# One place in the order moved for a projection, two gate floors, two gathers and a wait in a transformer block with experts

## Chip, cores and metric

The kernel runs on one core of one Trainium2 chip. The core's engines work side by side, each through its own row of instructions: TensorE (PE for its matmuls, PEld for its weight loads), VectorE (DVE), ScalarE (ACT), GpSimd (POOL) and SyncE (SP), which issues most of the DMAs. The metric is the device time of one execution in microseconds (us), lower is better. A figure for a kernel is the median of several runs.

## The reference

x has 2 batches of 1024 tokens of 512 features, in float32. Each batch has six rows of modulation, two for each scale, shift and gate:

```python
mod = (silu(c) @ wmod).reshape(2, 6, 1, 512)      # sa, ca, ga, sb, cb, gb
ga = (2 * (ga >= 0) - 1) * maximum(abs(ga), 0.25) # gb likewise
h = layernorm(x) * (1 + ca) + sa
q, k, v = elu(h @ Wq.T) + 1, elu(h @ Wk.T) + 1, h @ Wv.T   # 16 heads of 32
kv, z = k.T @ v, 1 / (q . sum(k) + 1e-6)                   # of each head, over the tokens
x = x + ga * ((q @ kv * z) @ Wo.T)
h = layernorm(x) * (1 + cb) + sb
logits = h / norm(h) @ router                              # 8 experts
combine = weights of the 2 largest of softmax(logits), made to sum to 1
x = x + gb * sum over e of combine[:, e] * (h @ Wa[e] @ Wb[e])   # rank 128
```

The attention is linear: kv and the sum of k are formed over all tokens of a batch before any of its tokens can use them. The gates ga and gb are "floored": their magnitude is raised to at least 0.25, their sign kept.

## The kernel before

The tokens are 16 tiles of 128, tiles 0 to 7 of batch 0 and 8 to 15 of batch 1. Each engine's program is written out by hand in the order in which it is to run; semaphores order one engine against another, and nothing is reordered by a scheduler. A name such as `q_parts` in a wait is the semaphore that the producing instruction counts up. An instruction that waits holds up everything behind it on its engine.

A projection of a tile is twelve matmuls of 512 columns: the float32 operands are split into a high and a low part, and three passes (high by high, high by low, low by high) of four chunks are added up in one bank of the accumulator memory (`project`, L1505). ScalarE makes the high part (`hT_hi`, L707) and VectorE the rest (`hT_lo`, L1024). h is turned by four transposes on TensorE ahead of that (`transpose_h`, L1490).

The phases, in order of time:

- **Tiles of batch 0** (`tile`). VectorE normalises h, TensorE projects it to k, v and q. The `gates` argument puts floors of gate rows into a tile on VectorE: four instructions over 512 columns for each row (`floor_gate`, L989 to L995). Tile 5 has that of ga for batch 0, tile 6 those of ga for batch 1 and of gb for batch 0. The gb floor of batch 1 stands alone between the rest of qz and the first step.
- **Seven steps** (`step(0)` to `step(6)`). Step i projects tile i + 9 to k, v and q, and in between carries tile i through attention (`attention`), the second norm and the router (`route`), as well as the transposes of qz of tile i + 1 (`transpose_qz`, L1616). qz is q times its normaliser z; m is kv times the output weights, made once for a batch (`make_m`, L1589). `step(6)` projects the last tile, 15.
- **The transition.** The last kv is masked (`mask_kv`, L1093), m of batch 1 is made, attention of tiles 7, 8 and 9 follows, and the first tiles of batch 1 go into the dense experts. VectorE adds the attention to x and takes its statistics (`add_attention` L1149, `norm_2`), GpSimd takes the inverse deviation (`inverse_std`, L523 and L525), VectorE forms h (L1019).
- **Dense steps** (`dense_step(10)` to `dense_step(15)`). Tokens of batch 1 go through all eight experts: up, times the combine weights (s), s turned by eight transposes (`transpose_s`, L1786), down, times gb (`gate_ffn`). Tokens of batch 0 go through the routed path: their rows of h were stored to DRAM, tables of slots were scattered by GpSimd (`scatter_rows`, L602), and 23 blocks of 128 rows, each of one expert, are gathered back. For a block SP loads its row numbers (`load_meta`, L446), GpSimd gathers the rows with an indirect DMA (`gather_block`, L613), TensorE turns them (L1662), ScalarE copies them and the expert's weights (L838, L853), TensorE takes them up (L1671) and down, VectorE splits the middle product (`upT_lo`, L1245) and gates the result (`y_blk`, L1252), GpSimd scatters it (L621). The table `SLOTS` says in which place of which dense step a block stands. Step 10 has the first two blocks.

SP's row in the stretch of the steps is: reload x for tiles 0 to 7 as their places come free, load wb (2 MB) behind the last q projection, reload x of tile 8, load wa again (`wa_f`, 2 MB) behind attention of tile 7, reload x of tiles 9 to 11, then the row numbers of the blocks. ScalarE splits wb into its high part in quarters (L828) soon after.

A q projection writes the bank `q_ps`; ScalarE reads it twice (`exp_q`, `relu_q`, L734, counted by `q_parts`), and VectorE puts the two together (`phi_q`, L1059). `make_m` waits for all q parts of its batch, since m uses that bank too.

## Time and profile before

| | before |
|---|---|
| time, median of 3 runs | 448.06 us (447.76 to 448.21) |
| time of the profiled execution | 448.48 us |
| its span, first to last instruction | 446.7 us |
| mean granted clock of TensorE | 0.985 of full speed |
| PE busy | 411.7 us (92%) |
| PEld busy | 329.7 us (74%) |
| DVE busy | 339.8 us (76%) |
| ACT busy | 161.8 us (36%) |
| POOL busy | 185.9 us (42%) |

The views used are the page of the profiled execution and answers of its trace. The chain of waits follows the execution back from its last instruction, at each step to what released it. The timeline lists instructions by their start; a bracket at a row's end gives the idle time of that engine just before it, and what ended it. "xN" is the number of instructions that a row groups, and its time is the time over all of them. The busy table of a stretch gives each engine's busy time in it and the granted clock of TensorE as a share of the upper of its two levels, 1.2 and 2.4 GHz.

### The profile page before, as it was taken

Reading aid. Unit: us, or ns where it says so; the run is one execution under the profiler, and the core shown is the slowest. Engines: PE = TensorE matmul, PEld = TensorE weight load, DVE = VectorE, ACT = ScalarE, POOL = GpSimd, SP = SyncE. Lnnn points to the kernel's source line nnn. Section 1 sums busy time; section 2 is a strip of 40 time slices with the busy share of each in tenths; the row PEclk is TensorE's granted clock in tenths of the full one; section 3 lists DMA queues with packets and bytes.
Section 4 is the critical chain, followed back from the end, with each engine's and each line's share of the span. In section 5 each row is a group of like instructions: output and inputs, shape, how many; then the busy total and the mean of one; then the engine's idle time right before and its main releaser. Section 6 shows DMA issues by size and latency. Waiting matters only on the chain.

```text
span 446.7 us, 6888 instructions
## 1 busy us (share of the span) xinstructions
PE 411.7 (92%) x2131; PEld 329.7 (74%) x2131; DVE 339.8 (76%) x738; ACT 161.8 (36%) x338; POOL 185.9 (42%) x225
## 2 busy tenths in 40 slices
PE   5999999899989999999995988969999999998996
PEld 2577777776868888788774776747877887886886
DVE  7777778887687999999978698845646647637796
ACT  1846554235313332433242251124344344442110
POOL 0044444323453664665640433163266276362211
PEclk9999999999989999999998899998999999999999
DMA  8999100000311032202367030023234245152933
GB/s 277 390 387 395 59 0 0 0 1 0 107 50 47 25 47 26 48 25 47 26 199 247 26 20 6 24 71 107 63 120 130 86 148 150 43 153 66 363 140 142
DMA packets 26225, 47.60 MB, mean 107 GB/s; under 512 B 6541, under 2 KB 6925, under 8 KB 26192
## 3 DMA queue, kind: packets, MB, share of 16 engines
q1 hardware_dynamic: 20848, 34.82, 25.0%
q0 software_dynamic: 4192, 10.26, 7.7%
q10 hardware_dynamic: 1152, 2.10, 1.2%
q8 instruction: 17, 0.28, 0.3%
q14 instruction: 16, 0.13, 0.1%
HBM read 36.51 MB, written 12.50 MB: 110 GB/s over the span
## 4 chain that ended last, share of the span: by engine, by line
PE 44%; DVE 27%; issue 10%; ACT 7%; POOL 6%; DMA 5%; ACTq 0%; POOLq 0%; SPq 0%; DVEq 0%
PE bank L1505 15%; DMA x_blk<-h_rows,meta_blk 5%; PE bank L1671 4%; PE bank L1739 2%; DVE bn L1000 2%; PE bank L1712 2%; PE bank L1713 2%; ACT hT_hi L707 2%; POOL var_eps L523 2%; PE bank L1662 2%; DVE h L1019 2%; DVE den L1130 2%; DVE q_ksum L1128 2%; PE bank L1484 2%; PE bank L1490 2%
## 5 line engine op out<-in xcount | busy, mean ns | idle before, releaser
L1505 PE MATMUL bank<-w_hi,hT_hi 128*128 128x512 f32 x192 | 57.6, 422 | 0.0
L523 POOL TENSOR_SCALAR var_eps<-mean_var 128x1 f32<-128x1 f32 x24 | 15.2, 632 | 96.5 <-DVE mean_var L1003 96.0
L1505 PE MATMUL bank<-w_lo,hT_hi 128*128 128x512 f32 x192 | 52.3, 394 | 0.1
L1505 PE MATMUL bank<-w_hi,hT_lo 128*128 128x512 f32 x192 | 51.8, 391 | 0.4 <-DVE hT_lo L1024 0.4
L1505 PEld LDWEIGHTS bank<-w_lo,hT_hi 128*128 128x128 f32 x192 | 36.5, 191 | 8.8 <-DVE w_lo L1028 0.5
L1505 PEld LDWEIGHTS bank<-w_hi,hT_lo 128*128 128x128 f32 x192 | 35.9, 188 | 8.9 <-DVE hT_lo L1024 1.1
L621 POOL DMA_INDIRECT parts<-y_blk,meta_blk x23 | 24.0, 1041 | 42.7 <-DVE y_blk L1252 39.1
L1505 PEld LDWEIGHTS bank<-w_hi,hT_hi 128*128 128x128 f32 x192 | 34.0, 192 | 6.8 <-issue 1.9
L544 POOL TENSOR_TENSOR k_acc<-k_acc,k_sb 128x512 f32<-128x512 f32 x14 | 24.3, 1734 | 24.4 <-DVE k_sb L1054 24.4
L1019 DVE SCALAR_TENSOR_TENSOR h<-h,rstd,mods 128x512 f32<-128x512 f32 x24 | 24.5, 1019 | 9.8 <-POOL rstd L525 9.4
L1245 DVE TENSOR_TENSOR upT_lo<-bank,upT_hi 128x128 fp32r<-128x128 f32 x23 | 6.7, 292 | 33.1 <-ACT upT_hi L843 32.9
L707 ACT ACTIVATE hT_hi<-bank 128x256 fp32r<-128x256 f32 x48 | 15.7, 377 | 38.7 <-PE bank L1505 27.2
L1712 PE MATMUL bank<-wa_hi,hT_hi 128*128 128x512 f32 x64 | 27.3, 426 | 0.0
L613 POOL DMA_INDIRECT x_blk<-h_rows,meta_blk x23 | 23.8, 1037 | 5.9 <-issue 5.1
L1024 DVE TENSOR_TENSOR hT_lo<-bank,hT_hi 128x512 fp32r<-128x512 f32 x24 | 16.5, 687 | 12.5 <-ACT hT_hi L707 12.4
L1671 PE MATMUL bank<-xT_blk,wa_blk 128*128 128x128 f32 x184 | 25.3, 282 | 0.3 <-DVE upT_lo L1245 0.2
L1713 PE MATMUL bank<-wa_lo,hT_hi 128*128 128x512 f32 x64 | 25.1, 393 | 0.0
L1671 PEld LDWEIGHTS bank<-xT_blk,wa_blk 128*128 128x128 f32 x184 | 23.2, 198 | 0.9 <-issue 0.9
L838 ACT ACTIVATE xT_blk<-bank 128x512 f32<-128x512 f32 x23 | 13.6, 592 | 28.0 <-PE bank L1662 28.0
L602 POOL DMA_INDIRECT slots<-meta,slot x16 | 19.8, 1238 | 7.7 <-issue 4.3
L1490 PE MATMUL bank<-ident,h 128*128 128x128 f32 x96 | 15.3, 283 | 8.3 <-DVE h L1019 8.3
L1490 PEld LDWEIGHTS bank<-ident,h 128*128 128x128 f32 x96 | 11.4, 143 | 14.4 <-DVE h L1019 6.5
(225 smaller groups left out, 1010.9 us busy)
## 6 DMA issues: line engine op xcount, KB each, us to landing
xq<-x SPq DMA_DIRECT2D x18, 256.0 KB, 4.1
wmod_raw<-wmod SPq DMA_DIRECT2D x4, 1024.0 KB, 15.1
part<-parts SPq DMA_DIRECT2D x16, 256.0 KB, 5.9
out<-xq SPq DMA_DIRECT2D x15, 256.0 KB, 2.5
wmod_raw<-wmod SPq DMA_DIRECT2D x4, 512.0 KB, 5.3
wo_f<-wo SPq DMA_DIRECT2D x2, 1024.0 KB, 11.3
wa_raw<-wa SPq DMA_DIRECT2D x1, 2048.0 KB, 17.3
xq<-x SPq DMA_DIRECT2D x1, 2048.0 KB, 19.9
```

The lines of the kernel that those rows point to most:

```text
L523: nc.gpsimd.tensor_scalar(var_eps[:], mean_var[:, 1:2], LN_EPS, None, ALU.add).then_inc(var_ready, 1)
L544: nc.gpsimd.tensor_tensor(k_acc[:], k_acc[:], k_sb[:], ALU.add).then_inc(k_added, 1)
L602: nc.gpsimd.indirect_dma_start(out=slots[:, :], out_offset=bass.IndirectOffsetOnAxis(ap=slot[:, n % ROWS, k:k + 1], axis=0), in_=meta[:, n ...
L613: nc.gpsimd.indirect_dma_start(out=x_blk[:, s % XBLK, :], out_offset=None, in_=h_rows[:, :], in_offset=bass.IndirectOffsetOnAxis(ap=meta_b ...
L621: nc.gpsimd.indirect_dma_start(out=parts[:, :], out_offset=bass.IndirectOffsetOnAxis(ap=meta_blk[:, s, 0:1].bitcast(U32), axis=0), in_=y_b ...
L707: nc.scalar.activation(hT_hi[:, cols(g, C // 2)], hT_ps[:, cols(g, C // 2)], ACT.Copy).then_inc(hT_hi_ready, 1)
L1019: nc.vector.scalar_tensor_tensor(out=h[:], in0=h[:], scalar=rstd[:, 0:1], in1=shift, op0=ALU.mult, op1=ALU.add).then_inc(h_ready, 1)
L1490: last = nc.tensor.transpose(hT_ps[:, cols(k)], h[:, cols(k)], ident[:])
L1505: last = mm(dst, part[:, cols(k)], w_of(k), start=(part is hi and w_of is w_hi_of and k == 0), stop=(part is passes[2][0] and w_of is pass ...
L1671: last = mm(up_ps, wa_blk[:, s % WBLK, cols(k)], xT_blk[s % 2][:, cols(k)], start=(k == 0), stop=(k == KC - 1))
L1712: mm(all_up_ps[j][:], hT_hi[:, cols(k)], wa_hi[:, k, cols(j, C)], start=(k == 0), stop=False)
L1713: mm(all_up_ps[j][:], hT_hi[:, cols(k)], wa_lo[:, k, cols(j, C)], start=False, stop=False)
```

## The change

Five edits of order:

1. The q projection of tile 15 leaves `step(6)`. It writes another bank, that of one of the attention results (`attn_ps[0]`), waits for the sum of attention that last read it (`x1_ready`), and stands behind `transpose_qz` of tile 9 and ahead of the turn of the first dense h. ScalarE's two readings of it move behind `split_qz` of tile 9. `make_m(1)` then waits for 15 q parts, and the first s transposes wait for all 16.
2. SP reloads x of tiles 8 and 9 ahead of the loads of wb and of wa. wb still waits for the last q projection.
3. The floor of gb for batch 0 leaves tile 6 and stands in `dense_step(10)` behind `gate_ffn`; the floor of gb for batch 1 leaves the place ahead of the steps and stands ahead of `add_attention` of tile 9.
4. In `dense_step(10)` GpSimd issues the gathers of the blocks 0 and 1 ahead of `inverse_std`; that of block 2 stays behind it.
5. The s transposes wait for the gated result of a block (`y_ready`) at the fifth of the eight, which is the first that writes the second bank.

```diff
+        last_q_ps = attn_ps[0]
...
             for n in range(TB):
                 reload_x(n)
+            reload_x(TB)
+            reload_x(TB + 1)
             sp.wait_ge(q_mm, NT)
             sp.dma_start(wb_raw[:], wb.rearrange("e r c -> r e c")).then_inc(wb_in, 16)
-            reload_x(TB)
             sp.wait_ge(attn_mm, TG)
             sp.dma_start(wa_f[:], chunked(wa)).then_inc(wa_in, 16)
-            reload_x(TB + 1)
...
+                if i == TG + 2:
+                    for s in range(2):
+                        gather_block(s)
                 if i + 1 < NT:
                     inverse_std(dense(i + 1))
                 if i == TG + 2:
-                    for s in range(3):
-                        gather_block(s)
+                    gather_block(2)
...
             split_qz(TG + 1)
+            phi_parts_q(NT - 1)
             split_hT(dense(TG))
...
-            tile(TB - 2, 0, gates=(1, 2))
+            tile(TB - 2, 0, gates=(1,))
...
                 gate_ffn(i - 1)
+                if i == TG + 2:
+                    floor_gate_row(3, GB, 0)
...
             rest_of_qz(0)
-            floor_gate_row(3)
...
             find_slots(TG - 2)
+            floor_gate_row(2, GB, 1)
             add_attention(TG + 1)
...
-                project_h(Q, q_ps, w_lo_ready=(w_lo_ready, 3) if first else None).then_inc(q_mm, 1)
+                dst = q_ps
+                if isinstance(i, int) and i == NT - 1:
+                    dst = last_q_ps
+                    pe.wait_ge(x1_ready, TG)
+                project_h(Q, dst, w_lo_ready=(w_lo_ready, 3) if first else None).then_inc(q_mm, 1)
...
-                pe.wait_ge(q_parts, (b + 1) * TB)
+                pe.wait_ge(q_parts, (b + 1) * TB - b)
...
                 if i == TG:
+                    pe.wait_ge(q_parts, NT)
                     pe.wait_ge(h2T_ready, TG)
...
-                    wait(pe, y_ready, BLOCKS if done == BLOCKS else done - 1)
                 for e in range(E):
+                    if e == EPB and done:
+                        wait(pe, y_ready, BLOCKS if done == BLOCKS else done - 1)
...
             transpose_qz(TG + 1, (qzT_lo_ready, TG + 1))
+            times_q(NT - 1)
             pe.wait_ge(qzT_lo_ready, TG + 2)
             transpose_h(dense(TG))
```

TensorE, in `step(6)`, before: L1579 is the sum of k, the L1505 rows are the q projection of tile 15, L1633 turns the rows h of tile 6.

```order
L1579 MATMUL bank<-k_acc,ones 128x512 [waits k_parts,k_added]
L1505 MATMUL bank<-w_hi,hT_hi 128x512 [waits q_parts]
L1505 MATMUL bank<-w_hi,hT_hi 128x512 x3
L1505 MATMUL bank<-w_lo,hT_hi 128x512 x4
L1505 MATMUL bank<-w_hi,hT_lo 128x512 x4
L1633 MATMUL bank<-ident,rows_70 128x128 [waits qzT_lo_ready,h2T_ready,h2_ready]
L1633 MATMUL bank<-ident,rows_70 128x128 x3
```

TensorE, in the transition, after (the lines stand some 7 to 11 higher): L1627 turns qz of tile 9, the L1512 rows are the same projection, L1497 turns h of tile 8.

```order
L1627 MATMUL bank<-ident,qz 128x128 [waits qzT_lo_ready,qz_ready]
L1627 MATMUL bank<-ident,qz 128x128 x3
L1512 MATMUL bank<-w_hi,hT_hi 128x512 [waits x1_ready,q_parts]
L1512 MATMUL bank<-w_hi,hT_hi 128x512 x3
L1512 MATMUL bank<-w_lo,hT_hi 128x512 x4
L1512 MATMUL bank<-w_hi,hT_lo 128x512 x4
L1497 MATMUL bank<-ident,h 128x128 [waits h_ready,qzT_lo_ready]
L1497 MATMUL bank<-ident,h 128x128 x3
```

The twelve matmuls moved past the turn of h of tile 6, kv and the router, m of batch 1 and attention of the tiles 7 and 8, and now come directly ahead of the turn of the first dense h.

VectorE, in the transition, before: L1201 and L1203 end the slots of tile 6, L1149 adds the attention of tile 9 to x, L1000 and L1003 are its statistics, L1167 begins the choice of experts of tile 7.

```order
L1201 TENSOR_REDUCE slot_f<-picked 128x2
L1203 CAST slot<-slot_f 128x2
L1149 TENSOR_TENSOR xq<-xq,bank 128x512
L1000 BN_STATS bn_145<-xq 128x6
L1003 BN_AGGR mean_var<-bn_145 128x2
L1167 TENSOR_SCALAR logits<-bank,inv_norm 128x8
```

VectorE, the same place, after:

```order
L1206 TENSOR_REDUCE slot_f<-picked 128x2
L1208 CAST slot<-slot_f 128x2
L995 TENSOR_SCALAR gate_sign<-mods 128x512
L997 TENSOR_SCALAR gate_sign<-gate_sign 128x512
L999 TENSOR_TENSOR mods<-mods,gate_sign 128x512
L1001 SCALAR_TENSOR_TENSOR mods<-mods,gate_sign 128x512
L1154 TENSOR_TENSOR xq<-xq,bank 128x512
L1006 BN_STATS bn_145<-xq 128x6
L1009 BN_AGGR mean_var<-bn_145 128x2
L1172 TENSOR_SCALAR logits<-bank,inv_norm 128x8
```

The four rows of a floor (L995 to L1001) now stand between the slots of tile 6 and the sum of attention of tile 9.

GpSimd, at the start of `dense_step(10)`, before: L523 and L525 are the inverse deviation for the dense h of tile 11, the L613 rows are the gathers of the blocks 0 to 2.

```order
L523 TENSOR_SCALAR var_eps<-mean_var 128x1 [waits h_ready,stats_ready]
L525 TENSOR_TENSOR rstd<-var_eps,minus_half 128x1 [waits var_ready]
L613 DMA x_blk<-h_rows,meta_blk 128x512 [waits h_stored2,meta_in0,h_stored1,h_stored0]
L613 DMA x_blk<-h_rows,meta_blk 128x512 [waits meta_in1]
L613 DMA x_blk<-h_rows,meta_blk 128x512 [waits meta_in2]
```

GpSimd, the same place, after:

```order
L614 DMA x_blk<-h_rows,meta_blk 128x512 [waits h_stored2,meta_in0,h_stored1,h_stored0]
L614 DMA x_blk<-h_rows,meta_blk 128x512 [waits meta_in1]
L524 TENSOR_SCALAR var_eps<-mean_var 128x1 [waits h_ready,stats_ready]
L526 TENSOR_TENSOR rstd<-var_eps,minus_half 128x1 [waits var_ready]
L614 DMA x_blk<-h_rows,meta_blk 128x512 [waits meta_in2]
```

Two gathers moved past the inverse deviation, which now waits behind them.

## Rows read from the trace of the kernel before

**Rows 1.** Page, part 4: shares of the chain that ended last, by engine.

```profile
PE 44%; DVE 27%; issue 10%; ACT 7%; POOL 6%; DMA 5%; ACTq 0%; POOLq 0%; SPq 0%; DVEq 0%
```

**Rows 2.** Chain of waits: start us, us, what; three times twelve matmuls.

```profile
127.27 4.05 PE bank L1505 x12
...
223.64 2.77 PE bank L1505 x12
...
245.08 4.82 PE bank L1505 x12
```

**Rows 3.** Busy by stretch: window, us, engines' busy (instructions); PEclk, DMA share, GB/s.

```profile
92.30:94.70 2.40, 2.40 (x17) 2.10 (x15) 2.24 (x4) 1.64 (x4) 0.00 (x0) 1.00 0.00 0
126.30:128.80 2.50, 2.49 (x9) 2.10 (x10) 2.46 (x3) 0.60 (x1) 1.72 (x1) 0.54 0.38 105
243.84:251.60 7.76, 7.61 (x27) 6.28 (x28) 5.15 (x16) 2.59 (x7) 1.28 (x2) 0.64 0.10 36
295.90:299.20 3.30, 0.01 (x1) 0.00 (x0) 0.69 (x1) 1.98 (x4) 2.69 (x3) 1.00 0.40 94
```

**Rows 4.** Timeline, TensorE, tile 6: start, us, engine, line, out<-in [idle <-releaser].

```profile
95.45 1.19 PE L1505 MATMUL bank<-w_hi,hT_lo 128*128 128x512 f32 x4 [0.38 <-DVE hT_lo L1024]
...
99.58 0.66 PE L1490 MATMUL bank<-ident,h 128*128 128x128 f32 x4 [0.19 <-DVE h L1019]
```

**Rows 5.** Timeline ahead of and in the first step, all engines.

```profile
119.31 0.63 ACT L734 ACTIVATE relu_q<-bank 128x512 f32<-128x512 f32 x1
...
122.07 0.69 DVE L1059 SCALAR_TENSOR_TENSOR xq<-exp_q,relu_q 128x512 f32<-128x512 f32 x1
...
126.31 0.96 PE L1616 MATMUL bank<-ident,qz 128*128 128x128 f32 x4 [2.15 <-DVE qz L1138]
...
134.61 0.66 ACT L707 ACTIVATE hT_hi<-bank 128x256 fp32r<-128x256 f32 x2 [0.71 <-PE bank L1505]
```

**Rows 6.** Timeline around the last q projection and the first dense tile.

```profile
227.78 0.69 DVE L1093 TENSOR_TENSOR kv_sb<-bank,head_mask 128x512 f32<-128x512 f32 x1 [2.03 <-PE bank L1556]
...
243.09 0.75 DVE L1019 SCALAR_TENSOR_TENSOR h<-h,rstd,mods 128x512 f32<-128x512 f32 x1
...
243.99 1.09 PE L1490 MATMUL bank<-ident,h 128*128 128x128 f32 x4 [3.55 <-DVE h L1019]
...
253.07 0.23 DVE L1167 TENSOR_SCALAR logits<-bank,inv_norm 128x8 f32<-128x8 f32 x1 [1.50 <-PE bank L1641]
...
259.21 1.91 ACT L828 ACTIVATE wb_hi<-wb_raw 128x2048 fp32r<-128x2048 f32 x1
```

**Rows 7.** DMA issues: line, queue, kind, count, KB each, median us to landing.

```profile
wb_raw<-wb SPq DMA_DIRECT2D x1, 2048.0 KB, 10.6
...
meta_blk<-slots SPq DMA_DIRECT2D x23, 2.0 KB, 1.6
```

**Rows 8.** Timeline: the longest indirect DMA, then the first gathered blocks.

```profile
212.43 2.81 POOL L602 DMA_INDIRECT slots<-meta,slot  x1 [0.18 <-issue]
...
289.01 6.38 SPq L446 DMA_DIRECT2D meta_blk<-slots  x6
...
293.59 0.79 POOL L523 TENSOR_SCALAR var_eps<-mean_var 128x1 f32<-128x1 f32 x1 [11.62 <-DVE mean_var L1003]
...
295.30 1.57 POOL L613 DMA_INDIRECT x_blk<-h_rows,meta_blk  x1 [0.26 <-issue]
...
296.84 1.28 ACT L853 ACTIVATE wa_blk<-wa_f 128x512 f32 x2 [0.19 <-issue]
...
299.93 0.60 ACT L838 ACTIVATE xT_blk<-bank 128x512 f32<-128x512 f32 x1 [1.81 <-PE bank L1662]
...
301.02 1.11 PE L1662 MATMUL bank<-ident,x_blk 128*128 128x128 f32 x4 [1.14 <-DMA x_blk<-h_rows,meta_blk]
```

**Rows 9.** Timeline, TensorE: qz in a dense step, s in the last block step.

```profile
344.29 0.66 PE L1616 MATMUL bank<-ident,qz 128*128 128x128 f32 x4 [0.15 <-DVE qz L1138]
...
407.24 1.06 PE L1786 MATMUL bank<-ident,s_sb 128*128 128x128 f32 x8 [0.94 <-DVE y_blk L1252]
```

More of the change, by code:

```diff
@@ L732, in phi_parts_q @@
                 wait(act, q_ready, i)
-                nc.scalar.activation(exp_q[:], q_ps[:], ACT.Exp)
-                nc.scalar.activation(relu_q[:], q_ps[:], ACT.Relu).then_inc(q_parts, 1)
+                bank = last_q_ps if isinstance(i, int) and i == NT - 1 else q_ps
+                nc.scalar.activation(exp_q[:], bank[:], ACT.Exp)
+                nc.scalar.activation(relu_q[:], bank[:], ACT.Relu).then_inc(q_parts, 1)
             def split_mod(d, b):
@@ L881, in step @@
                 copy_h2T(i)
-                phi_parts_q(t)
+                if t < NT - 1:
+                    phi_parts_q(t)
             def dense_step(i):
@@ L1066, in gate_wo, with floor_gate_row @@
                                         ALU.mult).then_inc(wo_gated, 1)
-            def floor_gate_row(gate):
-                n, e = GA + gate // B, gate % B
+            def floor_gate_row(g, n, e):
                 dve.wait_ge(mod_ready, B * (n + 1))
-                floor_gate(gate, n, e)
+                floor_gate(g, n, e)
             def tile(i, b, d=None, row=None, gates=(), wo=None):
@@ L1080, in tile @@
                     mod_sums(d, row, range(B))
-                for gate in gates:
-                    floor_gate_row(gate)
+                for e in gates:
+                    floor_gate_row(e, GA, e)
                 if wo is not None:
@@ L1799, in step @@
                     transpose_h(t + 1)
+                    times_q(t)
                 else:
                     sum_k(1)
-                times_q(t)
                 transpose_h2(i)
```

## The prediction

> **What bounds the kernel now.** I read the chain of waits first: its shares by engine are PE 44%, DVE 27%, "issue" 10% [rows 1]. So the end is set by TensorE and VectorE in turn, and an instruction on either counts only where the other engine stands still for it. The second view was the timeline of the stretches that the change touches, for the brackets that name an idle time and its releaser. They show TensorE standing still 0.38 and 0.19 us around the first moved floor [rows 4], 2.15 us after the second [rows 5], 3.55 us ahead of the first dense h [rows 6], 1.14 us for a second gathered block, following a longer wait for the first [rows 8], and 0.94 us ahead of a group of s transposes [rows 9]. The third view was busy time by stretch with the granted clock: after the idle 2.15 us the clock is 0.54 on average in the next 2.5 us, that is near the lower level, 1.2 GHz; after the idle 3.55 us it is 0.64 over 7.8 us [rows 3]. The chain has the price: twelve 512-column matmuls take 2.77 us at the upper level, 4.05 and 4.82 us behind those two idle times [rows 2].
>
> **A, the floor taken out of tile 6.** Four VectorE instructions, 2.24 us busy in 92.3 to 94.7 [rows 3]. TensorE waited only 0.38 us for the hT_lo behind them and 0.19 us for the next h [rows 4]. Without them both waits go, 0.57 us; the tile is otherwise full TensorE work that hides the remaining 1.7 us. Bounds 0 to 0.6.
>
> **B, the floor taken out ahead of the first step.** phi_q starts at 122.07 behind the floor; what it needs, relu_q, ends at 119.31+0.63 = 119.94 [rows 5]. So VectorE gains 2.1 us, and qz comes 2.1 us earlier, which removes TensorE's 2.15 us. With no such idle time the twelve matmuls behind take 2.77 in place of 4.05, 1.28 more, so TensorE gains 3.4. The step then meets ScalarE's hT_hi at 134.61: TensorE released it, but ScalarE itself was ready only at 134.61-0.71 = 133.90, behind the square of rows that VectorE feeds [rows 5]. That moves by 2.1 to 131.8. Gain 134.61-131.8 = 2.8 us, from which the steps start. Bounds 2.1 (clock not won) and 3.4.
>
> **C, the last q projection.** Its twelve matmuls (2.77) leave the place ahead of transpose_h2, add_kv and route. VectorE stood idle 2.03 us before mask_kv, which waits for add_kv [rows 6]; it can come forward by that and no more, so everything to h moves by 2.0. h, which ended at 243.09+0.75, ends at 241.8. TensorE's 3.55 us ahead of it now take the projection, and 0.8 us of idle time stay. I take the upper clock there: attention(9) then runs from 242.4 to 245.2, where it ended at 245.08+4.82 = 249.9. The added wait for x1 is for the sum of attention(7), which precedes attention(8) and so is long done; queued behind it is that h transpose, for which VectorE's hT_lo waits. The added wait of the s transposes for the q parts is met when the projection's relu ends, near 242.5, and those transposes follow choose(7). On ScalarE the exp and relu of the projection stand ahead of hT_hi and end before the transposes do.
>
> But a floor now stands in VectorE's row ahead of add_attention(9). VectorE was busy 5.15 us between 243.84 and 251.60, where add_attention and its statistics end [rows 3]. From 241.8 that work and the floor's 2.3 (2.24 busy, its gaps closed) take it to 249.3; choose(7) started at 253.07 [rows 6]. Gain 3.7. TensorE's side, 3.2 us from attention(9)'s end to choose(7), would be ready at 248.4, so 0.9 of the floor is exposed. Bounds: 2.6 if TensorE stays at the lower level (250.5), 4.7 if the floor is free.
>
> SP now issues x for tiles 8 and 9 ahead of wb; wb waits for the projection and is issued near 241.2, with wa_f behind. Its measured 10.6 us [rows 7] bring it to 251.8. ScalarE's first split of wb, 259.21 before [rows 6], comes at 255.5: 3.7 us in hand, price nothing; wa_f is wanted only by the blocks, 40 us later. x of tiles 8 and 9 now has no 2 MB load ahead of it, so it comes sooner.
>
> **D, two gathers ahead of inverse_std.** The meta rows are issued from 289.01 and take 1.6 us [rows 7, 8]; the first gather starts near 290.9 rather than 295.30. By its 1.57 us, and 1.3 for the second with its 0.3 us gap, GpSimd is free near 293.8, 0.2 late for the inverse_std of 293.59. TensorE has its first block at once; the next transposes wait for ScalarE, which in its order does square, two wa copies (until 296.84+1.28 = 298.12, plus the 0.2) and one xT copy of 0.60 [rows 8]: 298.9. They started at 301.02. Gain 2.1, TensorE still idle over 2 us there and at the lower clock as before. The floor of GB row 0 lies behind gate_ffn in VectorE's empty stretch (0.69 us busy of 295.9 to 299.2, [rows 3]); it ends near 299, and upT_lo, the next in the row, needs matmuls that start after 298.9. Cost nothing, up to 2.3 if that cover went. Bounds for D: 0.9 (GpSimd 1.2 late) and 3.7 (clock kept: about 1.6 more).
>
> **E, the split wait of the s transposes.** Four of eight run without y_blk, 0.4 us. At three of four steps TensorE soon waits for qz anyway (0.15 at 344.29, [rows 9]), so nothing is won; at the last, idle 0.94 us at 407.24, it is full until the end. Gain 0.4, bounds 0 and 1.6.
>
> **Sum.** 0.57+2.8+3.7+2.1+0.4 = 9.6. The profiled execution took 448.48 us, a span of 446.7 and 1.8 around it, 0.4 above the median 448.06. 448.48-9.6 = 438.9; by the median, **438.5 us**. All lower bounds together give 5.6 and 442.5, all upper ones 14.0 and 434.1.
>
> **Rivals.**
> 1. *The steps pace themselves.* If the seven steps of batch 1 were held by something not moved, A and B would be given back: 448.06-6.2 = 441.9. For it: TensorE hardly stands still there. Against: the chain runs through VectorE in each step, and each step's start depends on the last. 0.10.
> 2. *The gathers hold GpSimd.* An indirect DMA on GpSimd has taken 2.81 us (212.43, [rows 8]) against 1.57 here. Two such from 290.9, with the gap, end at 296.8; inverse_std is 3.2 late, D becomes -0.9 and the time 441.5. Against: only the longest took that. 0.12. The Trainium skill, "SBUF — State Buffer", section "SBUF: two separate sides", says that GpSimd cannot write its DMA descriptors while VectorE holds the port pair they share; by that rule moving gathers into VectorE's busy stretch is a loss, and the sum would be this rival's. The section "Who interferes with whom" adds that a VectorE instruction with one SBUF input does not contend; most of VectorE's large ones there read a bank, so I keep it a rival.
> 3. *The clock is not won back.* B at 2.1, C at 2.6: 440.3. For it: 0.8 us of idle time stay, beside another idle stretch ahead of attention(8). 0.15.
> 4. *wb comes late: slower.* ScalarE's first split stops everything behind it in its order. The price is the landing less 255.5. It eats all 9.6 us if the load takes over 24 us from its issue; at 28 us the time is 452. Against: 10.6 measured. 0.03.
>
> My forecast has 0.58; 0.02 is for gains that cancel. The range holds the time 8 times in 10 from 436.0 (D with its clock, C's floor half hidden) to 442.5 (all lower bounds, rivals 1 and 2). Faster by over 0.2%, about what a measurement can tell from no change: 0.94; within: 0.03; slower: 0.03.
>
> **What would show it.** The twelve q matmuls sit between the qz transposes and the dense h transposes, with attention(9) near 2.8 us (C). TensorE's 2.15 us are gone, no low clock follows (B). gate_sign runs right ahead of add_attention(9), which then waits for no TensorE. The first two gathers start before var_eps, and transposes of block 1 follow an xT copy, not a DMA (D). I am wrong if wb_hi waits for a DMA, if var_eps starts over 1 us behind its statistics, or if the seven steps do not start some 3 us earlier.

## Result, and the profile after

The changed kernel took 435.83 us (median of 4 runs, 435.45 to 436.27), the kernel before beside it 448.1 us (four runs, 447.76 to 448.21): a ratio of 0.9728, 95% interval 0.9711 to 0.9745. The forecast was 438.5 us, with a range from 436.0 to 442.5; the time lies 0.17 us below it. The profiled execution of after took 436.27 us.

The page of after: the span; busy time by engine; the shares of the chain that ended last.

```profile
span 434.4 us, 6883 instructions
PE 406.6 (94%) x2131; PEld 326.1 (75%) x2131; DVE 340.6 (78%) x738; ACT 161.5 (37%) x338; POOL 185.8 (43%) x225
...
PE 44%; DVE 28%; issue 11%; ACT 7%; POOL 5%; DMA 4%; ACTq 0%; SPq 0%; POOLq 0%; DVEq 0%
```

TensorE is busy 5.1 us less than before for the same 2131 matmuls. Most of that is time at the lower clock: the mean granted clock went from 0.985 to 0.996, and 0.011 of 440 us is 4.8 us. The other 7 us are idle time that went. The chain has nearly the same make-up as in [rows 1]: no engine took over.

The starts of the same instruction in both traces give the ledger. The second column is start before less start after, less the 0.17 us by which after was ahead already at the first turn of h (14.88 and 14.71).

| point (start before, start after) | ahead by | gained in this part | forecast |
|---|---|---|---|
| first turn of h behind tile 6's successor (113.52, 112.26) | 1.09 | A: 1.09 | 0.57 |
| turn of h in the second step (145.92, 141.87) | 3.88 | B: 2.79 | 2.8 |
| turn of qz in the later steps (188.14, 183.66) | 4.31 | 0.4, in no part of the sum | 0 |
| first s transposes (260.32, 252.90) | 7.25 | C: 2.9 | 3.7 |
| turn of qz in step 10's successor (310.93, 300.08) | 10.68 | D: 3.4 | 2.1 |
| turn of qz one step later (344.29, 332.32) | 11.80 | 1.1, in no part of the sum | 0 |
| last s transposes (436.32, 424.03) | 12.12 | E and the rest: 0.3 | 0.4 |

The rows of after at those places follow, from the timeline (start, duration, engine, line; lines stand some 7 to 11 higher than before). For A and B, TensorE around the place of the first floor and at the first turn of qz of the steps, and ScalarE's hT_hi in the first step; they answer to [rows 4, 5]:

```profile
93.85 1.07 PE L1512 MATMUL bank<-w_lo,hT_hi 128*128 128x512 f32 x4
94.76 1.07 PE L1512 MATMUL bank<-w_hi,hT_lo 128*128 128x512 f32 x4
...
98.39 0.60 PE L1497 MATMUL bank<-ident,h 128*128 128x128 f32 x4
...
123.03 0.66 PE L1627 MATMUL bank<-ident,qz 128*128 128x128 f32 x4
...
130.54 0.64 ACT L710 ACTIVATE hT_hi<-bank 128x256 fp32r<-128x256 f32 x2
```

None of them waits for anything now. For C, the transition: TensorE's moved projection, the turn of the first dense h and the dense logits; the floor's first and last instruction and the choice of tile 7 on VectorE; they answer to [rows 6]. In a fence of its own the busy time from the end of the router's matmuls on (us; PE, PEld, DVE, ACT, POOL; granted clock, DMA share, GB/s):

```profile
233.57 1.17 PE L1512 MATMUL bank<-w_hi,hT_hi 128*128 128x512 f32 x4
237.37 0.63 PE L1497 MATMUL bank<-ident,h 128*128 128x128 f32 x4 [0.80 <-DVE h L1025]
240.87 0.42 DVE L995 TENSOR_SCALAR gate_sign<-mods 128x512 f32<-128x512 f32 x1
...
242.51 0.69 DVE L1001 SCALAR_TENSOR_TENSOR mods<-mods,gate_sign 128x512 f32<-128x512 f32 x1
...
244.90 0.23 DVE L1172 TENSOR_SCALAR logits<-bank,inv_norm 128x8 f32<-128x8 f32 x1
...
245.28 0.27 PE L1738 MATMUL bank<-hT_hi,router 128*16 128x128 f32 x1 [1.44 <-DVE logits L1172]
```

```profile
243.84:248.34 4.50, 3.06 (x14) 2.21 (x14) 3.99 (x17) 1.09 (x4) 2.95 (x5) 0.65 1.04 419
```

TensorE's wait of 3.55 us is down to 0.80, as forecast. But it now waits 1.44 us for the logits that stand behind the floor on VectorE (0.47 us before), and the clock behind that wait is low. For D, GpSimd's two gathers and the inverse deviation, the turns of blocks 0 and 1, and the floor's last instruction beside GpSimd's add; they answer to [rows 8]. Behind them the busy time of that stretch, as above:

```profile
284.06 1.10 POOL L614 DMA_INDIRECT x_blk<-h_rows,meta_blk  x1 [9.50 <-DMA meta_blk<-slots]
285.47 0.96 POOL L614 DMA_INDIRECT x_blk<-h_rows,meta_blk  x1 [0.30 <-issue]
286.50 0.47 POOL L524 TENSOR_SCALAR var_eps<-mean_var 128x1 f32<-128x1 f32 x1
...
288.38 0.60 PE L1673 MATMUL bank<-ident,x_blk 128*128 128x128 f32 x4
...
290.48 1.43 POOL L636 TENSOR_TENSOR xq<-xq,ffn 128x512 f32<-128x512 f32 x1
...
290.82 1.64 DVE L1001 SCALAR_TENSOR_TENSOR mods<-mods,gate_sign 128x512 f32<-128x512 f32 x1
...
291.41 0.63 PE L1673 MATMUL bank<-ident,x_blk 128*128 128x128 f32 x4 [2.43 <-ACT xT_blk L842]
```

```profile
288.40:293.40 5.00, 2.57 (x21) 2.11 (x19) 3.98 (x7) 3.34 (x7) 4.26 (x5) 1.00 0.28 61
```

The turn of block 1 waits for ScalarE's xT, no longer for a DMA, and the clock stayed at its upper level behind 2.43 us of idle time.

### The profile page after: what moved, and what is told of

The parts are those of the page before. It is cut to its first block, busy times and chain, and to the rows that moved or that the text cites. A ratio compares the mean times of both kernels' runs of the same rounds, so it can differ in the third digit from the quotient of the medians.

```text
span 434.4 us, 6883 instructions
## 1 busy us (share of the span) xinstructions
PE 406.6 (94%) x2131; PEld 326.1 (75%) x2131; DVE 340.6 (78%) x738; ACT 161.5 (37%) x338; POOL 185.8 (43%) x225
## 4 chain that ended last, share of the span: by engine, by line
PE 44%; DVE 28%; issue 11%; ACT 7%; POOL 5%; DMA 4%; ACTq 0%; SPq 0%; POOLq 0%; DVEq 0%
PE bank L1512 13%; PE bank L1682 4%; PE bank L1750 3%; DMA x_blk<-h_rows,meta_blk 3%; PE bank L1723 3%; PE bank L1724 2%; DVE bn L1006 2%; DVE den L1135 2%; ACT hT_hi L710 2%; DVE h L1025 2%; DVE q_ksum L1133 2%; PE bank L1673 2%; DVE xq L1154 2%; PE bank L1759 2%; PE bank L1760 2%
## 5 line engine op out<-in xcount | busy, mean ns | idle before, releaser
L1512 PE MATMUL bank<-w_hi,hT_hi 128*128 128x512 f32 x192 | 56.4, 415 | 0.0
L1512 PE MATMUL bank<-w_lo,hT_hi 128*128 128x512 f32 x192 | 51.8, 391 | 0.1
L1512 PE MATMUL bank<-w_hi,hT_lo 128*128 128x512 f32 x192 | 51.7, 391 | 0.0
L1512 PEld LDWEIGHTS bank<-w_lo,hT_hi 128*128 128x128 f32 x192 | 36.0, 188 | 8.6 <-DVE w_lo L1034 0.5
L1512 PEld LDWEIGHTS bank<-w_hi,hT_lo 128*128 128x128 f32 x192 | 36.0, 188 | 8.2 <-DVE hT_lo L1030 0.3
L1512 PEld LDWEIGHTS bank<-w_hi,hT_hi 128*128 128x128 f32 x192 | 33.4, 189 | 6.1 <-issue 1.4
L1682 PEld LDWEIGHTS bank<-xT_blk,wa_blk 128*128 128x128 f32 x184 | 22.3, 192 | 1.0 <-issue 1.0
L725 ACT ACTIVATE exp_k<-bank 128x512 f32<-128x512 f32 x16 | 9.6, 598 | 31.8 <-PE bank L1512 29.5
L987 DVE SCALAR_TENSOR_TENSOR mod_acc<-wmod_raw,silu_c,mod_acc 128x512 f32<-128x512 f32 x30 | 20.7, 746 | 0.4
```

Source lines behind the costliest of these rows:

```text
L987: last = nc.vector.scalar_tensor_tensor(out=acc[:], in0=wmod_raw[:, n, k, :], scalar=silu_c[:, k, b:b + 1], in1=acc[:], op0=ALU.mult, op1= ...
L1512: last = mm(dst, part[:, cols(k)], w_of(k), start=(part is hi and w_of is w_hi_of and k == 0), stop=(part is passes[2][0] and w_of is pass ...
L1682: last = mm(up_ps, wa_blk[:, s % WBLK, cols(k)], xT_blk[s % 2][:, cols(k)], start=(k == 0), stop=(k == KC - 1))
```

## Experiments

Eleven runs in three sets, each set on one chip with its own runs of the kernel before. That kernel varied more in them than beside the first measurement: 446.9 us (445.37 to 448.24), 446.87 (445.49 to 450.11) and 445.93 (445.37 to 448.08). Ratios are against the runs of the same set; the finer readings are from the profiles. The diffs show the lines that matter.

**The floor out of tile 6, alone.**

```diff
-            tile(TB - 2, 0, gates=(1, 2))
+            tile(TB - 2, 0, gates=(1,))
...
                 gate_ffn(i - 1)
+                if i == TG + 2:
+                    floor_gate_row(3, GB, 0)
```

> The kernel before, with only the floor of gb for batch 0 taken out of tile 6 and put behind gate_ffn in dense_step(10). Theory 1, the sum as predicted: TensorE's idle time in the brackets goes, 0.38+0.19 = 0.57 us, so 447.5. Theory 2, from the starts of neighbouring groups in the two traces (a group that waits starts 0.54 and 0.35 us late, and the ones behind it lose another 0.2): 1.1 us, so 447.0. In the profile the hT_hi of tile 8 (103.09 before) starts at 102.5 by theory 1, at 102.0 by theory 2. The gap of 0.32 us on VectorE ahead of k_sb at 172.8 in the trace of before, with no releaser, stays where it is if it belongs to the step, and goes or moves if it belongs to the place of the code in VectorE's program (then up to 0.4 us more).

446.0 us, ratio 0.9975 (0.9956 to 0.9994). The timeline of TensorE, to be laid beside [rows 4]:

```profile
94.11 1.07 PE L1506 MATMUL bank<-w_lo,hT_hi 128*128 128x512 f32 x4
95.01 1.07 PE L1506 MATMUL bank<-w_hi,hT_lo 128*128 128x512 f32 x4
95.92 1.07 PE L1506 MATMUL bank<-w_hi,hT_hi 128*128 128x512 f32 x4
...
98.64 0.60 PE L1491 MATMUL bank<-ident,h 128*128 128x128 f32 x4
```

The group ahead of that of hT_lo, in the trace of before:

```profile
94.00 1.07 PE L1505 MATMUL bank<-w_lo,hT_hi 128*128 128x512 f32 x4
```

Here a group of four starts 0.90 us behind the last, though a group shows 1.07 us: groups overlap. So a wait costs what the start-to-start distance shows over 0.90, not what its bracket shows. Before, the group of hT_lo started at 95.45 and the one ahead of it at 94.00, 1.45 us apart: a loss of 0.55 with a bracket of 0.38. The turn of h comes 0.94 us earlier than before though this execution began 0.17 later: 1.1 us, theory 2. VectorE's gap of 0.32 us in the fourth step went too, without any edit near it: from the turn of qz at 172.64 to that at 188.14 is 15.50 us before, 15.12 here. The gap, before, and the same instruction in this run:

```profile
172.83 0.69 DVE L1054 SCALAR_TENSOR_TENSOR k_sb<-exp_k,relu_k 128x512 f32<-128x512 f32 x1 [0.32 <-issue]
```

```profile
171.47 0.69 DVE L1054 SCALAR_TENSOR_TENSOR k_sb<-exp_k,relu_k 128x512 f32<-128x512 f32 x1
```

**The floor out from ahead of the steps, alone.**

```diff
             rest_of_qz(0)
-            floor_gate_row(3)
...
             find_slots(TG - 2)
+            floor_gate_row(3)
             add_attention(TG + 1)
```

> The kernel before, with only the floor of gb for batch 1 taken from ahead of the first step and put ahead of add_attention of tile 9, where VectorE of the kernel before is idle for 1.90 us and then 1.50 us ahead of the choice of tile 7: there it costs nothing. Theory as predicted: the steps start 2.8 us earlier, limited by ScalarE's square, and no step gives it back: 445.3. If the gap of 0.32 us on VectorE at 172.8 goes too: 444.9. Rival 1 of the prediction, the steps pace themselves: 448. In the profile hT_hi of the first step (134.61 before) starts at 131.8, and TensorE's clock is 1.00 behind it.

443.56 us, ratio 0.9934 (0.991 to 0.9957). hT_hi of the first step on ScalarE, and the dense logits on TensorE:

```profile
131.57 0.64 ACT L707 ACTIVATE hT_hi<-bank 128x256 fp32r<-128x256 f32 x2
...
248.40 0.22 PE L1727 MATMUL bank<-hT_hi,router 128*16 128x128 f32 x1 [1.46 <-DVE logits L1167]
```

134.61 less 131.57, less the 0.15 us by which this execution was ahead, is 2.9 us: B as worked out against this trace of before, and no step gives it back, so rival 1 is out. The expectation that the floor is free at its new place was wrong: TensorE waits 1.46 us for the logits here too. The medians of the set differ by 3.3 us, near the 2.8 of B and the 0.4 of VectorE's gap, which went here as well.

**The last q projection and the reloads, alone.** Edits 1 and 2 of the change on the kernel before, without edits 3 to 5; two of the places are shown.

```diff
+            reload_x(TB)
+            reload_x(TB + 1)
             sp.wait_ge(q_mm, NT)
...
             transpose_qz(TG + 1, (qzT_lo_ready, TG + 1))
+            times_q(NT - 1)
             pe.wait_ge(qzT_lo_ready, TG + 2)
```

> The kernel before, with only the last q projection moved (with its bank, waits, ScalarE's readings) and SP's reloads ahead of wb; both floors stay where they were, so none stands ahead of add_attention of tile 9. Theory F (the trace of after lost 0.97 us to the exposed floor and 0.75 us to the lower clock that TensorE's 1.44 us of idle time ahead of the dense logits brought): without the floor the gain at the s transposes of tile 8 is 2.95+1.0+0.75 = 4.7 us, so 443.4. Rival (the transition itself gives only the 2.95 us that after showed): 445.1. By theory F TensorE's idle time ahead of the dense logits is near 0.5 us, as before, and the granted clock behind it is 1.00.

443.18 us, ratio 0.992 (0.9895 to 0.9945). The dense logits, and the clock around them:

```profile
247.51 0.22 PE L1735 MATMUL bank<-hT_hi,router 128*16 128x128 f32 x1 [0.47 <-DVE logits L1171]
```

```profile
244.00:250.00 6.00, 5.53 (x36) 4.54 (x35) 4.33 (x16) 1.71 (x6) 2.97 (x5) 1.00 1.00 386
```

No floor, a wait of 0.47 us, the upper clock throughout. Against the trace of before the turn of qz in the steps is 1.22 us ahead (142.28 and 141.06) and the first s transposes 5.94 (260.32 and 254.38): 4.7 us from these edits, theory F to the tenth, and the forecast's upper bound for C. Some of the 4.7 is the low clock of that one execution of before: against the trace of its repeat (below) the same distance is 3.8 us, and the medians of the set differ by 3.7, between theory F and its rival. The 0.9 us ahead in the steps beside the early begin of 0.3 are not this edit's: TensorE waits its 2.14 us there as before, but the clock stayed up (below).

**The gathers, alone.** Edit 4 on the kernel before.

```diff
+                if i == TG + 2:
+                    for s in range(2):
+                        gather_block(s)
                 if i + 1 < NT:
                     inverse_std(dense(i + 1))
                 if i == TG + 2:
-                    for s in range(3):
-                        gather_block(s)
+                    gather_block(2)
```

> The kernel before, with only the two gathers moved ahead of inverse_std in dense_step(10). As predicted (TensorE at the lower clock behind its idle time): the transposes of block 1 come 2.1 us earlier and the gain stays 2.1, so 446.0. Theory K (in after TensorE's single wait of 2.43 us was followed by the upper clock, where before 3.33 and 1.14 us were followed by the lower one): 2.2 at the transposes and 1.2 more by the clock, 3.4, so 444.7. Theory L, the gather of block 6 (5.67 us to landing in the trace of before, 4 or less in that of after) lands early because of this edit: 0.9 more, so 443.8; if its landing is chance or belongs to another edit, not. In the profile: starts of the transposes of block 1, the granted clock of the 5 us behind, and that landing.

443.55 us, ratio 0.9916 (0.9889 to 0.9943).

```profile
298.61 0.63 PE L1664 MATMUL bank<-ident,x_blk 128*128 128x128 f32 x4 [2.47 <-ACT xT_blk L840]
300.02 0.63 PE L1664 MATMUL bank<-ident,x_blk 128*128 128x128 f32 x4
```

```profile
294.00:299.00 5.00, 2.53 (x16) 2.00 (x15) 1.59 (x3) 2.47 (x5) 3.99 (x7) 1.00 0.50 131
```

The turn of block 1 comes 2.4 us earlier than before (301.02), that of block 2 3.6 (303.64). At the step's begin 0.2 was there already; 2.2 came at block 1, near the 2.1 forecast, and 1.2 behind it with the clock: theory K, in this execution. From the turn of block 5 to that of block 6 it took 6.70 us in the trace of before, 6.00 here, 5.85 in the two kernels with a floor moved alone, 6.60 with the projection moved alone: theory L, that block 6 lands early because of this edit, is out.

**The floor ahead of add_attention(9) cut in two.** floor_gate_1 holds its first two instructions, floor_gate_2 the other two.

```diff
-            floor_gate_row(2, GB, 1)
+            floor_gate_1(2, GB, 1)
             add_attention(TG + 1)
...
             scale_up(TG + 1)
+            floor_gate_2(2, GB, 1)
             add_attention(TG + 2)
```

> The changed kernel, with the floor of gb for batch 1 cut in two: its first two instructions (0.9 us) stay ahead of add_attention of tile 9, where the trace of after leaves VectorE about 1.4 us before the router's matmuls end; the last two (1.4 us) go ahead of add_attention of tile 10, where VectorE of after is idle for 1.31 us. Theory F: the 0.97 us of the floor that TensorE waited for go, and with them the lower clock behind TensorE's 1.44 us of idle time (0.75 us): 1.7 us less than after, near 434.1. Rival, the clock falls there in any case: 0.9 less, 434.9. Rival, the second half shows: h of tile 10 comes late, and TensorE's wait of 0.81 us for it grows by over 0.5: no gain. In the profile: idle time of TensorE ahead of the dense logits (1.44 in after, 0.5 expected), the clock behind it, and the wait for h of tile 10.

435.81 us, ratio 0.9741 (0.9708 to 0.9774). The dense logits on TensorE; then the clock behind three waits: for the logits, for h of tile 10 and wb's low part, for xT of block 0.

```profile
244.60 0.22 PE L1754 MATMUL bank<-hT_hi,router 128*16 128x128 f32 x1 [0.47 <-DVE logits L1187]
```

```profile
244.13:248.63 4.50, 4.03 (x24) 3.21 (x24) 4.05 (x21) 1.25 (x5) 3.81 (x6) 1.00 1.04 416
268.86:274.00 5.14, 4.74 (x17) 3.72 (x18) 4.63 (x9) 1.47 (x4) 3.08 (x3) 0.67 0.00 0
291.07:294.10 3.03, 3.03 (x15) 3.03 (x16) 1.08 (x1) 0.79 (x2) 2.56 (x3) 0.50 0.09 15
```

The wait is 0.47 us and the clock behind it 1.00: the first s transposes start 1.44 us before those of after, in an execution that began 0.34 later, 1.8 us and theory F. Then the clock fell at two waits of the same length as in after, where it had stayed up, and took 1.1 and 1.2 us back. So the wait and the clock behind it are shown to be the floor's; the gain of this version in time is not shown here.

**The wait of the s transposes, undone.** Edit 5 taken out of the changed kernel.

```diff
+                    wait(pe, y_ready, BLOCKS if done == BLOCKS else done - 1)
                 for e in range(E):
-                    if e == EPB and done:
-                        wait(pe, y_ready, BLOCKS if done == BLOCKS else done - 1)
```

> The changed kernel, with the s transposes waiting for the gated block ahead of all eight again. As predicted: 0.4 us slower than after, all of it at the last step. By the two traces, 0.3: the s transposes come 0.5 us earlier in each of steps 10 to 12, and TensorE gives that back at the wait for qz (0.64 us in after, 0.15 before); at the last step it keeps 0.3. So 436.1 to 436.2; that is less than the spread of runs, and the profile decides: with the edit undone the wait for qz in steps 11 and 12 should be 0.15 again and their starts unchanged against their block's. It is also one more execution of the gathers moved ahead (does the clock stay at 1.00 behind TensorE's wait of 2.4 us?) and of block 6's landing.

436.72 us, ratio 0.9765 (0.9731 to 0.9798). Step 10 and step 13:

```profile
296.44 1.06 PE L1798 MATMUL bank<-ident,s_sb 128*128 128x128 f32 x8 [0.50 <-DVE y_blk L1257]
299.98 0.66 PE L1627 MATMUL bank<-ident,qz 128*128 128x128 f32 x4 [0.15 <-DVE qz L1143]
...
395.56 1.07 PE L1798 MATMUL bank<-ident,s_sb 128*128 128x128 f32 x8 [0.94 <-DVE y_blk L1257]
```

In step 10 the turn of qz starts within 0.1 us of after's 300.08, with or without the edit: the 0.50 us go over into the wait for qz. At the last step the turn of h behind comes at 411.46 against 410.85; 0.2 of the difference was there before that step. So E is 0.4, all at the end, as forecast. The time could not have shown it: the spread of these runs is 435.5 to 437.37.

**The reloads back in their old place.** Edit 2 taken out of the changed kernel.

```diff
-            reload_x(TB)
-            reload_x(TB + 1)
             sp.wait_ge(q_mm, NT)
             sp.dma_start(wb_raw[:], wb.rearrange("e r c -> r e c")).then_inc(wb_in, 16)
+            reload_x(TB)
             sp.wait_ge(attn_mm, TG)
             sp.dma_start(wa_f[:], chunked(wa)).then_inc(wa_in, 16)
+            reload_x(TB + 1)
```

> The changed kernel, with SP's reloads of x for tiles 8 and 9 behind the loads of wb and of wa again, as before. Theory as predicted: x of these tiles is wanted late, and nothing waits for it: same as after, 435.8, and the only sign is when wb lands. Rival (the reload belongs to the gain): with wb issued only behind the late q projection, x of tile 8 comes behind 2 MB, the sum of attention and x for tile 8 waits, and the time is 1 us or more longer.

450.75 us, ratio 1.0082 (1.0053 to 1.0111): slower than the kernel before. SP's row, the sum for tile 8 on VectorE and the turn of its h:

```profile
236.61 0.38 SPq L456 DMA_DIRECT2D wb_raw<-wb  x1
237.08 0.53 SPq L429 DMA_DIRECT2D xq<-x  x1
...
246.89 0.69 DVE L1154 TENSOR_TENSOR xq<-xq,bank 128x512 f32<-128x512 f32 x1 [14.03 <-DMA xq<-x]
...
250.84 1.09 PE L1497 MATMUL bank<-ident,h 128*128 128x128 f32 x4 [14.26 <-DVE h L1025]
```

x of tile 8 is wanted near 233, not late; behind wb, which waits for the moved projection, it is issued at 237.08 and has its 2 MB ahead of it. My expectation was wrong by 15 us. The forecast had the reloads come sooner and put nothing on it. In truth edit 1 hangs on edit 2: with the late projection and the old place of the reloads, TensorE waits 14.26 us for h in place of 0.80, more than all five edits gain.

**A candidate: the cut floor, and the first xT of the blocks ahead of the square.**

```diff
-                if s == 0:
-                    copy_wa(0)
-                    copy_wa(1)
-                    copy_xT(0)
                 if s + 1 < BLOCKS:
                     copy_xT(s + 1)
...
+                if i == TG + 2:
+                    copy_wa(0)
+                    copy_wa(1)
+                    copy_xT(0)
                 if i + 1 < NT:
                     square_sum(i + 1)
```

The diff is ScalarE's row: the first copies leave the first block's place and stand ahead of the square in dense_step(10). The floor of gb for batch 0 is cut too, its first half between statistics and h of tile 11.

> A candidate beyond the change: split_floor, and in dense_step(10) ScalarE copies the experts' weights and the first xT of the blocks ahead of the square of h, not behind it; the floor of gb for batch 0 is cut in two there, its first half in VectorE's wait for rstd (0.86 us in after). In after TensorE waits 2.43 us for that xT, which stands behind square and 1.29 us of weight copies. xT can start when the first transposes end, 0.1 to 0.2 us behind them, so near 289.1 in place of 290.68: 1.5 us less than split_floor, near 432.6. Rival: the first copy of weights or the square then delays something else (GpSimd's inverse norm, the logits), and less than 0.7 comes. Rival: the second half of the floor, then only just ahead of upT_lo, shows.

434.33 us, ratio 0.9705 (0.9672 to 0.9738).

```profile
289.48 0.63 PE L1690 MATMUL bank<-ident,x_blk 128*128 128x128 f32 x4 [0.78 <-ACT xT_blk L842]
291.64 0.66 PE L1690 MATMUL bank<-ident,x_blk 128*128 128x128 f32 x4 [0.64 <-DMA x_blk<-h_rows,meta_blk]
```

The wait for xT is 0.78 us in place of 2.4; 0.64 us for the gather of block 2 come up behind it. Against the floor cut alone that is 1.5 us less in the median of the same set, as expected; the 432.6 us expected rested on 434.1 for the floor cut alone, which took 435.81.

**Three repeats.** The kernel before, the changed kernel and the candidate once more, on one chip.

> The kernel before once more, unchanged, for a second look at two things that its profile showed once. Theory chance: the landing of block 6's gather (5.67 us in the first profile; later than 5 in one of eight profiles since, that of the last q projection moved alone) and the clock behind TensorE's idle 2.15 us ahead of the first step (lower in three of four profiles that have that wait) differ from execution to execution; then either may come out otherwise here, each worth 0.8 to 0.9 us. Theory fixed: both are as in the first profile. VectorE's gap of 0.32 us ahead of k_sb in the fourth step stays, since the code is the same.

One run, 445.74 us. The clock behind the first step's wait of 2.15 us, and behind the waits for the first blocks:

```profile
126.14:128.64 2.50, 2.50 (x13) 2.15 (x14) 2.46 (x3) 0.60 (x1) 1.73 (x1) 1.00 0.41 105
...
299.16:301.66 2.50, 2.50 (x12) 2.50 (x13) 0.00 (x0) 0.60 (x1) 2.02 (x3) 0.50 0.17 49
```

The same code, the same wait, and another clock behind it than in [rows 3]; and 5.99 us from block 5 to block 6 against 6.70. VectorE's gap of 0.32 us is there again. Theory chance holds for the first two. The gap goes with the code: it stands in the four profiles with both floors ahead of it in VectorE's row, and in none of the nine with one or both taken away. Why it stands there stays open.

> The changed kernel once more, against the kernel before on one chip and beside the candidate. Ratio 0.973 to 0.977: the first runs gave 0.9728 where the kernel before stood at 448.1, and this kernel before has since stood at 446.9. In the profile: TensorE waits 1.44 us ahead of the dense logits, and the clock behind it is lower again if that wait decides it, or not if it is chance (then 0.75 us less); behind the wait of 2.4 us for xT of block 0 the clock was 1.00 in three of five profiles with that wait (1.2 us).

436.85 us, ratio 0.9783 (0.9757 to 0.9808), a little outside what was expected: the kernel before ran at 445.93 beside it. The clock behind the 1.44 us, and behind the wait for xT:

```profile
245.73:250.23 4.50, 4.50 (x19) 3.29 (x20) 3.97 (x22) 1.40 (x5) 3.85 (x5) 0.62 1.03 421
291.92:294.42 2.50, 2.16 (x17) 1.90 (x18) 1.35 (x2) 1.17 (x3) 2.02 (x3) 1.00 0.01 3
```

> The candidate (floor of gb for batch 1 cut in two, first xT of the blocks ahead of the square) once more, beside the changed kernel on one chip. By the two profiles 2.0 us less than after; by the medians of different jobs 1.5. If its gain is only the clock's chance, the difference is under 0.5.

433.56 us, ratio 0.9714 (0.9688 to 0.974). 3.3 us under the changed kernel on the same chip, and the ranges don't touch (433.06 to 434.15, 436.56 to 437.38): the candidate beats both kernels, by more than the 1.5 to 2.0 expected. Between the two profiles 1.75 us of it come in the transition (the floor's wait and the clock behind it), and 1.62 at step 10, where the clock behind the wait for xT was up in both. Of its five runs four had a mean granted clock of 1.000, where the changed kernel's had 0.995 or 0.996; in the set before that held for one of the candidate's six. How much of that comes from the shorter waits and how much is chance is not shown.

## Why the prediction missed

The direction held, and so did the paths by which A, B, D and E were to gain. What failed is the size of A, the clock in C and in D, and a sum that left two things out; 9.6 us was 2.7 short of the first measurement. By the ledger that is 0.5 for A, 0.4 for the gap, -0.8 for C, 1.3 for D, 1.1 one step later, -0.1 for E, and 0.2 of the begin. The steps, as the prediction put them:

- **A, failed in size.** "TensorE waited only 0.38 us ... and 0.19": 0.57 us forecast, 1.1 measured, also alone. The brackets were added up, though groups overlap by 0.16 us and lose another 0.1 to start again; the bounds, 0 to 0.6, came from the brackets too.
- **B, right against the trace it was read from.** 2.8 forecast, 2.79 in the change and 2.9 alone, with ScalarE's square as the limit. What was wrong is how sure it took the low clock: of five profiles with that wait of 2.15 us the clock behind it stayed up in two, and where it did, in the repeat of before, B is 2.0, just under its lower bound.
- **C, failed after its last row.** Its working ends at choose(7), 3.7 us earlier; the trace has 253.07 and 244.90, that is 8.17, of which 4.3 came from the steps and 0.17 from the start: 3.7. But the 0.9 us of floor that the text called exposed made TensorE wait 1.44 us in place of 0.47, and the text, which had priced the clock behind the old waits of B and C, did not price that behind the new one. It took 0.8 more: 2.9. Without the floor the step is 4.7, and 3.8 against the repeat of before.
- **D, failed in its clock.** The turn of block 1 was to come 2.1 us earlier and came 2.2 earlier, behind an xT copy and no DMA. "At the lower clock as before" did not hold: 1.2 us more, which is the largest single miss. In six profiles with the gathers ahead and xT behind the square, the clock stayed up in four; with the gathers behind, in none of five. Why it falls in some and not in others stays open.
- **E, right**, 0.4 at the last step and nothing elsewhere.
- **Not in the sum.** 0.4 us for a gap in VectorE's row that goes where code ahead of it is taken away, and 0.9 us of step 11 that is the late landing of one gather in the one execution from which the sum was made. Another 0.2 of that step is not explained.

The low end of the range, 436.0, held D's clock, but neither A's true size nor the gap nor that the trace of before was itself an unlucky execution. The second profile of the kernel before took 445.74 us where the first took 448.48, and 2.5 us of that are the clock in the first step (0.8), the clock in the transition (1.0) and the gather (0.7).

In the last set the change was worth 9.1 us, near the sum, and that is luck. Between the repeat of before and the first profile of after the same parts are 1.0 (A), 2.0 (B), 0.4 (the gap), 2.0 (C), 3.5 (D), 0.3 and 0.3 (E), together 9.5: A and D gave 0.5 and 1.4 more than forecast, B and C 0.8 and 1.7 less.

None of the signs against it came: wb_hi waited for no DMA, var_eps started 0.4 us behind its statistics, and the seven steps started 3.9 us earlier, A included. Of the rivals, the first is out by the floor's experiment. The third did not come where it was placed, as the clock is 1.00 behind the 0.80 us that stayed; a clock fell at another place, behind the 1.44 us. The fourth did not come (wb landed in 10.0 us). The second, gathers that hold GpSimd, did not come: the two took 1.10 and 0.96 us, in 284 to 286 where VectorE was busy 1.9 of 2.0 us. The Trainium skill, "SBUF — State Buffer", section "SBUF: two separate sides", calls the port pair that VectorE and GpSimd share an exclusive lock, under which the later of the two is blocked for the whole instruction of the first. For the gathers this trace does not put that to the test: VectorE's four instructions in 284 to 286 read at most one operand from SBUF. On these the Trainium skill, "SBUF — State Buffer", section "Who interferes with whom", has a condition that the prediction leaves out: they do not contend with GpSimd outside VectorE's 2-port modes. The trace agrees with the lock the other way round: the floor's last instruction, both inputs in SBUF, took 1.64 us beside GpSimd's add at 290.48, and 0.69 at 242.51, where GpSimd was idle. It cost nothing, as upT_lo behind it was ready to start only at 293.34.

## What to carry to other kernels

Read a TensorE wait from the distance between the starts of neighbouring groups, compared with the same groups undisturbed; here, where groups overlap, the bracket was too small. Price the clock of each wait that a change leaves or makes, not only of those that it removes, and take it as a chance over several profiles. When a producer moves, look at every transfer that its queue holds behind it: here two reloads decided some 14 us.

## What was not expected of the hardware

The granted clock in the 2.5 us behind five waits of TensorE, from the busy time by stretch of each run (1.00 is the upper level throughout, 0.50 the lower; the wait in brackets, in us, where the text uses it; in the three to four us ahead of the s of tile 9 TensorE waits 0.8, 0.4 and 0.4 us in all of them):

| kernel | first step's qz | first dense h | dense logits | s of tile 9 | turn of block 1 |
|---|---|---|---|---|---|
| before | 0.54 (2.15) | 0.50 (3.55) | 1.00 (0.47) | 1.00 | 0.50 (3.33, 1.14) |
| before, repeat | 1.00 (2.15) | 0.69 (3.55) | 1.00 (0.47) | 1.00 | 0.50 (3.39, 1.14) |
| floor of tile 6 alone | 0.76 | 0.52 | 1.00 | 0.50 | 0.50 |
| other floor alone | 1.00 (none) | 1.00 (3.55) | 0.61 (1.46) | 1.00 | 0.55 |
| projection alone | 1.00 (2.14) | 1.00 (0.80) | 1.00 (0.47) | 1.00 | 0.50 |
| gathers alone | 0.51 | 0.50 | 1.00 | 1.00 | 1.00 (2.47) |
| after | 1.00 (none) | 1.00 (0.80) | 0.50 (1.44) | 1.00 | 1.00 (2.43) |
| after, repeat | 1.00 | 1.00 (0.80) | 0.69 (1.43) | 1.00 | 1.00 (2.43) |
| wait of s undone | 1.00 | 1.00 | 0.50 (1.44) | 1.00 | 1.00 (2.43) |
| floor cut | 1.00 | 1.00 | 1.00 (0.47) | 0.50 | 0.50 (2.41) |
| reloads back | 1.00 | 0.50 (14.26) | 1.00 (0.47) | 0.50 | 0.50 (2.40) |
| candidate | 1.00 | 1.00 | 1.00 (0.47) | 0.50 | 1.00 (0.78) |
| candidate, repeat | 1.00 | 1.00 | 1.00 (0.47) | 1.00 | 1.00 (0.78) |

The length of a wait alone doesn't tell the clock behind it: 3.55 us left it up once in five, waits of 1.43 to 1.46 took it down four times in four, 2.4 did either. What decides it stays open. Where a fall was followed through the traces it cost 0.8 to 1.2 us. The spread of the kernel before goes with it: of its 38 runs in the three sets, the nine with a mean granted clock of 0.992 took 445.37 to 446.53 us, the thirteen with 0.985 or less 447.21 to 450.11.

A gather's landing differs likewise. The four gathers of the blocks 5 to 8, us from issue to landing, by the view of the tile x_blk, of before:

```profile
DMA to landing us min/median/max: 3.5/3.9/5.7
```

and of after:

```profile
DMA to landing us min/median/max: 3.4/3.6/4.0
```

The long one is block 6's. It took 5.7 us in before and 5.0 in its repeat, 3.7 in after and 5.2 in its repeat, so neither kernel has a landing of its own there. The distance from the turn of block 5 to that of block 6 followed: 6.70 and 5.99 us, 5.82 and 6.26.
